# Attention and routed experts on one core: GpSimd normalises the next batches, and VectorE makes four of six low parts

**Profile.** One profiled execution on the slowest core, in us unless ns is written; L12 is line 12 of the kernel. 1 busy time (PEld: TensorE's weight loads), 2 busy tenths in 40 slices (PEclk: granted clock), 3 DMA queues, 4 the chain that ended last, 5 costly groups with the idle time before them and its releaser, 6 DMA issues.

```text
span 697.3 us, 17362 instructions
## 1 busy us (share of the span) xinstructions
PE 681.0 (98%) x5503; PEld 601.8 (86%) x5504; DVE 504.6 (72%) x1246; ACT 475.2 (68%) x875; POOL 228.2 (33%) x169
## 2 busy tenths in 40 slices
PE   8899999999999998999999999999999999999996
PEld 4667777777777776599999999999999999999996
DVE  8899889898989878747577675556777454577544
ACT  5687979696969696776567774447775444677553
POOL 2054242423232324633232432225233222322422
PEclk9999999999999999999999999999999999999999
DMA  9856484747474648855455663336646333454531
GB/s 273 217 159 178 100 237 98 236 98 236 99 232 103 200 105 232 232 174 160 87 96 132 129 167 47 47 51 106 179 66 168 51 52 52 80 135 103 69 47 24
DMA packets 87205, 91.65 MB, mean 131 GB/s; under 512 B 60049, under 2 KB 73361, under 8 KB 84897
## 3 DMA queue, kind: packets, MB, share of 16 engines
q1 hardware_dynamic: 71426, 59.36, 34.0%
q0 software_dynamic: 13872, 18.75, 15.3%
q10 hardware_dynamic: 1872, 13.11, 5.2%
HBM read 39.32 MB, written 26.67 MB: 95 GB/s over the span
## 4 chain that ended last, share of the span: by engine, by line
PE 81%; DVE 7%; issue 4%; ACT 3%; POOL 2%; DMA 2%; SPq 1%; POOLq 0%; DVEq 0%
PE F L527 9%; PE F L528 9%; PE F L529 9%; PE WK L527 5%; PE WK L529 4%; PE WK L528 4%; PE F L596 4%; PE NUM L527 4%; PE NUM L529 4%; PE NUM L528 4%; PE DEN L605 4%; PE DEN L527 4%; PE DEN L529 4%; PE DEN L528 4%; DVE kp L1468 3%
## 5 line engine op out<-in xcount | busy, mean ns | idle before, releaser
L1932 POOL DMA_INDIRECT out<-ysb,icur x75 | 121.5, 1620 | 270.1 <-DVE ysb L1763 241.2
L1218 ACT ACTIVATE h<-F,b1c 128x384 f32<-128x384 f32 x200 | 112.1, 574 | 140.0 <-PE F L529 133.7
L1740 DVE TENSOR_TENSOR hl<-h,hh 128x768 fp32r<-128x768 f32 x100 | 95.9, 960 | 111.5 <-ACT hh L1222 111.5
L1063 ACT ACTIVATE e_ring<-F 128x512 f32<-128x512 f32 x256 | 145.6, 621 | 37.8 <-PE F L590 34.2
L527 PE MATMUL F<-gxh,wh 128*128 128x384 f32 (+1 forms) x400 | 128.6, 321 | 0.4 <-DVE wl L1641 0.4
L528 PE MATMUL F<-gxl,wh 128*128 128x384 f32 (+1 forms) x400 | 128.0, 320 | 0.0
L529 PE MATMUL F<-gxh,wl 128*128 128x384 f32 (+1 forms) x400 | 128.0, 320 | 0.0
L1866 POOL DMA_INDIRECT xg<-rows,slots x64 | 63.1, 986 | 173.7 <-PE F L590 158.2
L1468 DVE SCALAR_TENSOR_TENSOR kp<-F,e_ring 128x512 f32<-128x512 f32 x128 | 82.7, 680 | 12.6 <-PE DEN L605 6.2
L1468 DVE SCALAR_TENSOR_TENSOR qp<-F,e_ring 128x512 f32<-128x512 f32 x128 | 85.2, 684 | 7.8 <-ACT e_ring L1063 6.4
L1222 ACT ACTIVATE hh<-h 128x768 fp32r<-128x768 f32 x100 | 84.6, 846 | 3.3
(11 more groups left out here) (261 smaller groups left out, 1550.1 us busy)
## 6 DMA issues: line engine op xcount, KB each, us to landing
wraw<-experts ACTq DMA_DIRECT2D x12, 1024.0 KB, 6.2
gblk<-xg SPq DMA_DIRECT2D x100, 96.0 KB
Sk<-kdh SPq DMA_DIRECT2D x64, 128.0 KB, 2.3
Sq<-qdh SPq DMA_DIRECT2D x64, 128.0 KB
xin<-x SPq DMA_DIRECT2D x8, 512.0 KB
Sk<-kdl SPq DMA_DIRECT2D x32, 128.0 KB, 2.3
Sq<-qdl SPq DMA_DIRECT2D x32, 128.0 KB
xres<-x SPq DMA_DIRECT2D x8, 512.0 KB
```

The lines of the kernel that those rows point to most:

```text
L1063: A(e_ring[:, u % 4, :], F[u % 4][:, :], ACT.Exp, bias=EXP_BIAS, scale=1.0 / DOWN).then_inc(exp_done, 1)
L1218: A(h32[:, m, :], F[m % 4][:, 0:T], ACT.Gelu, bias=b1c[:, w, m:m + 1]).then_inc(gelu, 1)
L1740: V.tensor_tensor(hl[:, 2 * q:2 * q + 2, :], h32[:, 2 * q:2 * q + 2, :], f32(hh[:, 2 * q:2 * q + 2, :]), ALU.subtract).then_inc(hl_rdy, 1)
L1932: pool.indirect_dma_start(out, bass.IndirectOffsetOnAxis(icur[:, s, :], 0), ysb[:, s, :], None, bounds_check=last_token, compute_op=ALU.ad ...
```

**Old kernel.**

| | before |
|---|---|
| median of 3 runs | 701.46 us (699.79 to 702.02) |
| profiled execution | 699.42 us, its span 697.3 us |
| TensorE busy | 681.0 us (98%) |
| VectorE busy | 504.6 us (72%) |
| ScalarE busy | 475.2 us (68%) |
| GpSimd busy | 228.2 us (33%) |
| granted clock | 0.998 |

**Task.**

```python
xn = _layernorm(x, axis=-1)                       # x: 8 x 512 x 256, f32
out = x + attention(xn) + experts(xn)

# attention: 16 heads of 16, 128 features
q, k, v = split(xn @ W_qkv.T)
q_p = elu(einsum('bhnd,hdf->bhnf', q, proj)) + 1.0
k_p = elu(einsum('bhnd,hdf->bhnf', k, proj)) + 1.0
kv = einsum('bhnf,bhnd->bhfd', k_p, v)
attn = einsum('bhnf,bhfd->bhnd', q_p, kv) / (einsum('bhnf,bhf->bhn', q_p, k_p.sum(2)) + 1e-08)
attn = attn @ W_out.T + b_out

# experts: 8, top 2 by logits of xn, softmax over the two
h = gelu(xn @ W1[e] + b1[e]);  out_e = h @ W2[e] + b2[e]
```

**Modification.** VectorE keeps the statistics, the variance and the seed of the root for batches 2 to 7; GpSimd does the eleven further steps of the root and writes the normalised rows, in the same iteration, after it has copied the rows of the batch before. For the k and q groups 0, 1 and 2 of the next batch and for head group 0, VectorE subtracts the high part from the bank and writes the low part itself; the products with the negated identity and ScalarE's copies for these four are gone in the loop. Group 3 and head group 1 stay as they were, and so does all that stands ahead of and behind the loop.

```diff
@@ TensorE, iteration
                 if u == 11:
                     kv(b, 1)
-                    qk_rest(b + 1, 0)
-                if u == 18:
-                    qk_rest(b + 1, 1)
                 if u == 21:
-                    if not first:
-                        heads_rest(b - 1, 0)
                     v_logits(b + 1, 1)
                 if u == 23:
-                    qk_rest(b + 1, 2)
@@ ScalarE, iteration
-                if u == 11:
-                    qk_lo(b + 1, 0)
                 if u == 19:
-                    qk_lo(b + 1, 1)
                     v_copy(b + 1, 0)
-                    if not first:
-                        at_lo(b - 1, 0)
-                if u == 22:
-                    qk_lo(b + 1, 2)
@@ VectorE
+        def qk_low(b, i):
+            dve.wait_ge(qkh_rdy, 4 * b + i + 1)
+            high, low = ((kdh, kdl), (qdh, qdl))[i // 2]
+            V.tensor_tensor(low[:, i % 2, :], QK_BANK[i][:, :], f32(high[:, i % 2, :]), ALU.subtract).then_inc(qkl_rdy, 1)
+        def heads_low(b):
+            dve.wait_ge(ath_rdy, 2 * b + 1)
+            V.tensor_tensor(atl[:, 0, :], AT_BANK[0][:, :], f32(ath[:, 0, :]), ALU.subtract).then_inc(atl_rdy, 1)
...
-                if u == 0 and not first:
-                    norm_rows(b + 1, 0, 4)
...
-                    for i in STEPS_AT.get(u, ()):
-                        norm_step(b + 2, i)
+                    if u == 19:
+                        for i in range(SEED_STEPS):
+                            norm_step(b + 2, i)
+                if u == 12:
+                    qk_low(b + 1, 0)
+                if u == 18:
+                    qk_low(b + 1, 1)
+                if u == 22 and not first:
+                    heads_low(b - 1)
+                if u == 23:
+                    qk_low(b + 1, 2)
@@ GpSimd
+        def norm(b, i):
+            pool.wait_ge(seed_rdy, i + 1)
+            G.tensor_tensor(rtmp[:, 0, :], seed, seed, ALU.mult).then_inc(root_step, 1)
+            pool.wait_ge(root_step, ROOT_STEPS * i + 1)
+            G.tensor_tensor(rtmp[:, 1, :], rtmp[:, 0, :], var[:, :], ALU.mult).then_inc(root_step, 1)
...
+            G.tensor_tensor(root, rtmp[:, 0, :], cubic, ALU.mult).then_inc(root_step, 1)
+            pool.wait_ge(root_step, ROOT_STEPS * i + 11)
+            pool.wait_ge(rows_rdy, b)
+            pool.wait_ge(xT_full, KT * b)
+            pool.sem_inc(root_rdy, 1)
+            for n in range(NT):
+                last = G.tensor_scalar(xn[:, n, :], xin[:, n, :], mv[:, n, 0:1], rs[:, 1, n:n + 1], ALU.subtract, ALU.mult)
+            last.then_inc(xn_rdy, 1)
...
         copy_rows(1)
-        with pool.Fori(1, NB - 1) as b:
+        norm(2, 0)
+        with pool.Fori(1, NB - 2) as b:
             send(b)
             add_bias(b - 1)
             copy_rows(b + 1)
+            norm(b + 2, b)
+        send(NB - 2)
+        add_bias(NB - 3)
+        copy_rows(NB - 1)
```

More of the change, by code:

```diff
@@ L53 @@
 C_T, C_LIM, C_OFF = 324, 336, 344
-C_END = C_OFF + E * TT
+C_ROOT = C_OFF + E * TT
+C_END = C_ROOT + 4
+CUBE = 0.375
 def constants():
@@ L66, in constants @@
     c[:, C_PAD:C_PAD + SUB] = p[:, None] + P * np.arange(SUB) + TOKENS
+    c[:, C_ROOT:C_ROOT + 4] = (-10.0 / 3.0, 5.0, -0.5 * CUBE ** 3, 1.5 * CUBE)
     c[:, C_EPS] = 1e-8 * DOWN * (p % 32 >= HD)
@@ L245, in build @@
     xn_first = sem("xn_first")
+    seed_rdy = sem("seed_rdy")
+    root_step = sem("root_step")
+    root_rdy = sem("root_rdy")
     xT_full = sem("xT_full")
@@ L320, in build @@
     ROUTE_STEPS = 8
-    NORM_STEPS, CUBE = 9, 0.375
-    STEPS_AT = {19: (0, 1), 21: (2,), 23: (3, 4), 24: (5,), 25: (6,), 26: (7,), 29: (8,)}
+    NORM_STEPS = 9
+    SEED_STEPS, ROOT_STEPS = 2, 11
     PIECES, PIECE = 4, 1024
@@ L1040, in qk_lo @@
         def qk_lo(b, i):
-            act.wait_ge(qkr_full, 4 * b + i + 1)
+            act.wait_ge(qkr_full, i + 1 if isinstance(b, int) and b == 0 else 4 + b)
             A((kdl, qdl)[i // 2][:, i % 2, :], QK_BANK[i][:, :], ACT.Copy).then_inc(qkl_rdy, 1)
@@ L1069, in at_lo @@
         def at_lo(b, g):
-            act.wait_ge(atr_full, 2 * b + g + 1)
+            act.wait_ge(atr_full, {NB - 2: NB - 1 + g, NB - 1: NB + 1 + g}[b] if isinstance(b, int) else b + 1)
             A(atl[:, g, :], AT_BANK[g][:, :], ACT.Copy).then_inc(atl_rdy, 1)
@@ L1364, in norm_step @@
             elif i == 1:
-                link(V.tensor_scalar(seed.bitcast(I32), var[:, :].bitcast(I32), -0.5, float(0x5F3759DF), ALU.mult, ALU.add))
+                guess = V.tensor_scalar(seed.bitcast(I32), var[:, :].bitcast(I32), -0.5, float(0x5F3759DF), ALU.mult, ALU.add)
+                if isinstance(b, int) and b < 2:
+                    link(guess)
+                else:
+                    guess.then_inc(seed_rdy, 1)
             elif i == 2:
@@ L1860, in copy_rows, with constant @@
             nc.gpsimd.tensor_copy(rows[:, :, 0:D], xn[:, :, :]).then_inc(rows_rdy, 1)
+        def norm(b, i):
+            G = nc.gpsimd
+            seed, cubic, root = rs[:, 1, :], rs[:, 0, :], rs[:, 1, :]
+            def constant(k):
+                return cst[:, C_ROOT + k:C_ROOT + k + 1].to_broadcast([P, NT])
+            pool.wait_ge(seed_rdy, i + 1)
+            G.tensor_tensor(rtmp[:, 0, :], seed, seed, ALU.mult).then_inc(root_step, 1)
+            pool.wait_ge(root_step, ROOT_STEPS * i + 1)
+            G.tensor_tensor(rtmp[:, 1, :], rtmp[:, 0, :], var[:, :], ALU.mult).then_inc(root_step, 1)
+            pool.wait_ge(root_step, ROOT_STEPS * i + 2)
+            G.tensor_tensor(rtmp[:, 0, :], rtmp[:, 1, :], constant(0), ALU.add).then_inc(root_step, 1)
+            pool.wait_ge(root_step, ROOT_STEPS * i + 3)
+            G.tensor_tensor(rtmp[:, 0, :], rtmp[:, 0, :], rtmp[:, 1, :], ALU.mult).then_inc(root_step, 1)
+            pool.wait_ge(root_step, ROOT_STEPS * i + 4)
+            G.tensor_tensor(rtmp[:, 0, :], rtmp[:, 0, :], constant(1), ALU.add).then_inc(root_step, 1)
+            pool.wait_ge(root_step, ROOT_STEPS * i + 5)
+            G.tensor_tensor(cubic, rtmp[:, 0, :], seed, ALU.mult).then_inc(root_step, 1)
+            pool.wait_ge(root_step, ROOT_STEPS * i + 6)
+            G.tensor_tensor(rtmp[:, 0, :], cubic, cubic, ALU.mult).then_inc(root_step, 1)
+            pool.wait_ge(root_step, ROOT_STEPS * i + 7)
+            G.tensor_tensor(rtmp[:, 1, :], rtmp[:, 0, :], var[:, :], ALU.mult).then_inc(root_step, 1)
+            pool.wait_ge(root_step, ROOT_STEPS * i + 8)
+            G.tensor_tensor(rtmp[:, 0, :], rtmp[:, 1, :], constant(2), ALU.mult).then_inc(root_step, 1)
+            pool.wait_ge(root_step, ROOT_STEPS * i + 9)
+            G.tensor_tensor(rtmp[:, 0, :], rtmp[:, 0, :], constant(3), ALU.add).then_inc(root_step, 1)
+            pool.wait_ge(root_step, ROOT_STEPS * i + 10)
+            G.tensor_tensor(root, rtmp[:, 0, :], cubic, ALU.mult).then_inc(root_step, 1)
[6 more added lines that the diff above has]
+            last.then_inc(xn_rdy, 1)
```

**Outcome.** Change in run time: +2.3%.

| | before | after |
|---|---|---|
| median of 8 runs | 699.93 us (699.51 to 702.02) | 716.63 us (714.80 to 718.26) |
| ratio, 95% interval | | 1.0228 [1.0211, 1.0245] |
| profiled execution, its span | 699.42 us, 697.3 us | 717.08 us, 715.2 us |
| granted clock | 0.998 | 0.992 |

What follows compares the result with a forecast made beforehand. TensorE was taken to wait for VectorE's features between units 14 and 27; six batches at +1.2 us and the first at about +0.5 made +7.7 us, taken as 6: 707.5 us, range 697 to 712.

Steps and rivals of the forecast that it cites:

- the four subtractions: VectorE, ahead of feature 23: four new passes per batch, 2.6 us in all.
- idle time and three steps fewer: VectorE ahead of feature 23: three root steps gone, some 0.45 us, and idle spells of 0.32 and about 0.25 us filled.
- unit 27 about 1.5 us late: TensorE in the batch loop: unit 27, waiting for feature 23, starts about 1.5 us later; dense behind it until the next batch.
- The price of a pass: VectorE: each new subtraction is 0.69 us in the row of the same shape, pitched about 0.64 us.
- the prediction's mechanism: Between units 14 and 27 the four feature banks are full, and TensorE waits for VectorE's features; unit 27 about 1.5 us later.
- 0.23 us for each product with the negated identity: TensorE: each product removed holds it 0.23 us; 27 are worth 6.2 us if TensorE set the pace everywhere.
- the prediction's strongest rival: VectorE catches up within four banks, TensorE stays the limit, 27 products come off whole: 695.2 us; faster by over 0.3%, 0.22.
- The 0.3 us to be given back behind unit 27: VectorE has slack there, without the normalised rows (1.38 us) and four other root steps; 0.3 us given back.
- time to spare: GpSimd, a third busy, has the time of about twelve units for its part of the layer norm.
- "About 0.5 us" for the first batch: The first batch of the loop was to lose about 0.5 us, beside six batches at +1.2 us.
- The discount: Whole kernel: the summed loss of 7.7 us was taken as 6 us, since part of the backlog may be absorbed.

**Why the direction was right and the size wrong.**

**The main cause.** The kernel took 716.63 us instead of 699.93 (by the ratio of the runs 2.28% more), and most of that, 1.65%, came because the low part of k group 1 moved from ScalarE into VectorE's queue. It frees the bank that TensorE's very next block, the head transposes, writes to. On ScalarE it ended at 212.72 and the transposes started at 212.78. On VectorE it stands behind a reciprocal, products, the statistics, two features and the aggregates, and TensorE stands still for 2.1 us in five batches. Moving this part alone in the kernel before cost 1.65% (712.83 us against 701.10, the clock that the wait costs included); with it alone put back on ScalarE, the changed kernel was only 0.63% slower than the kernel before (705.33 us), so it held 1.65% there too. Moving the same instruction ahead of the statistics, with no work changed, brought the loss from 2.28% down to 0.98% (707.40 us).

**The step that failed.** The prediction took features to be all that TensorE waits for on VectorE, and so counted the four subtractions as load: 2.6 us more ahead of feature 23, less what idle time and three steps fewer could absorb, and unit 27 about 1.5 us late. It never asked which TensorE instruction waits for each low part. Measured from the first kv product of the batch to unit 27, it was 15.35 us (203.46 to 218.81) and became 17.66 (218.63 to 236.29): 2.3 us late. Of that, 2.04 us are the wait for the bank, at unit 20. The two effects don't add up either: while TensorE stands, VectorE works its backlog off and then idles for 1.16 us. The price of a pass was slightly off: the next instruction on VectorE started 0.60 us behind each (222.62 to 223.22), which makes 2.4 us for four instead of 2.6.

**The load itself** is real but small, and here the prediction's mechanism holds. With group 1 back on ScalarE and the other three low parts on VectorE, a batch took 35.65 us instead of 35.04, in TensorE's waits for features, and the way from the first kv product to unit 27 took 15.98 us instead of 15.35: 0.6 us for three passes. The prediction's own sum gives about 0.9 for three. That kernel, without the wait for the bank, was still 0.63% slower, of which GpSimd's part, measured alone, is 0.20%. So the direction isn't mere luck, but more than two thirds of the size came from a wait that the prediction didn't have.

**The products.** 0.23 us for each product with the negated identity was right: in the same batch, from the third kv product to unit 20 the kernel before took 2.93 us and the changed one 2.69, with one product less. That 27 of them would come off whole, 695.2 us, was the prediction's strongest rival. It needed VectorE to have room, and VectorE was the engine that TensorE waited for.

**The 0.3 us to be given back behind unit 27**, for rows and steps that VectorE no longer had to do there, didn't come: from unit 27 to the first kv product of the next batch it was 19.7 us before and 19.7 us after. The rows and steps taken from VectorE were in slack: with them alone handed to GpSimd the batch stayed at 35.00 us.

**GpSimd** was said to have time to spare. That holds from the second step on, but not at the first: with only the layer norm's last steps and rows handed to it, its four rows took 4.84 us there, TensorE's transposes waited 1.69 us for them, and the kernel took 0.20% longer [0.06, 0.34]. In the changed kernel the same wait was 1.09 us. GPSIMD Engine Reference of the Trainium skill, section 4.1, calls one-input operations on GpSimd roughly line-rate. This trace differs for the rows: a normalised row of 128x256 (one input, two values per partition) took 1218 ns there and 407 ns on VectorE, while GpSimd's plain copy of 128x1024, four times as long, took 1.05 us.

**The first batch and the clock.** "About 0.5 us" for the first batch was too little. Its kv state's transpose starts 2.06 us later in the profiled execution, but 0.89 us of that stands already at 22.93 against 22.04 us, ahead of anything that the change touches, and none of it in the four experiments (22.00 to 22.04). The step to the next batch is 4.3 us longer; with group 1 back on ScalarE it was 1.4 us longer, and the 2.9 us between the two hold the wait for the bank and the lowered clock of that step (mean 0.95). The waits also cost clock. Around the first wait TensorE is busy for 1.14 and 1.07 us of two stretches of 2 us, and in the next stretch the granted clock is 0.50, the lower level of 1.2 GHz. Behind the second wait it is 0.60 and 0.54, and the batch that holds this one, from 84.27, took 38.93 us, against 37.33 at full clock. The kernel before held 1.00 through the whole loop. Runs of the changed kernel with a mean clock of 0.997 and 0.989 took 714.8 and 718.3 us, so by estimate from these runs the clock is worth about 2 us of the median's loss.

**The discount** from 7.7 to 6 us, because "a part of the backlog may be absorbed", took the number further from the 16.7 us measured. Without the wait for the bank even 6 us would have been too much: the 0.63% left with group 1 back on ScalarE are 4.4 us.

That TensorE doesn't work round the wait fits what the Trainium skill says in TensorE: Matmul & The Clock Gate, Step-by-step: what each phase is for: weight loads may be pulled ahead of matmuls in flight, and the matmuls stay in program order. In this trace no product of units 21 to 23 or of the q group starts ahead of the transposes at 229.95, nor does a weight load of theirs, though the feature that unit 21 waits for was done at 229.04.

**What to carry to other kernels.**

Before an operation is moved to another engine, list who waits for its result and how soon, buffers and banks among it: a result that frees a bank used 0.06 us later can't go behind 4 us of queue, however much room the engine's busy share shows. If it must move, put it first in the queue at the point where its input is ready, and what can wait behind it; here that took back more than half of the loss, and leaving it on ScalarE took back more. And look at the first pass of a pipeline by itself, where the head start that the loop gives isn't there yet: GpSimd's rows were late there and nowhere else.

**What was not expected of the hardware.**

A wait of 2.1 us in TensorE's queue sometimes costs 1.4 to 1.6 us more in clock. It does not each time: with group 1 moved alone, every second batch took 38.3 us at a mean granted clock of 0.96 and the others 36.9 at 1.00, with the same wait in each, and of the changed kernel's five such waits only the first two were followed by a lowered clock in the profiled execution. What decides it no run here shows.

VectorE's features weren't slowed by a busier GpSimd: a combining pass took 680 ns with GpSimd at 11 us per batch and at 17. One operation was, the 128x32 addition of the router's bias. In the changed kernel it took 485 to 499 ns in the three batches where it ran inside GpSimd's four rows, as here (the rows last from 234.22 to 239.07), and 178 to 182 ns elsewhere:

```profile
237.95 0.50 DVE L1409 TENSOR_TENSOR lg<-lraw,br_bc 128x32 f32<-128x32 f32 x1
```

The kernel with GpSimd's part alone shows the same: 465 to 478 ns in the five batches where the two overlap and 182 in the other three. Where GpSimd writes no rows in the loop, before the change and with group 1 moved alone, it took 180 to 184 ns in all. How much an overlap costs varies: with group 1's low part early it was 189 to 201 ns. It is a third of a microsecond per batch at most, and with GpSimd's part alone the batch stayed at 35.00 us.
